# Softmax attention on one core: value products two steps behind their scores

### Which function is being tuned?

```python
qvk = (h @ Wqvk).reshape(b, s, 3, H, HD)
q, v, k = (qvk[:, :, 0], qvk[:, :, 1], qvk[:, :, 2])
scores = jnp.einsum('bshi,bthi->bsth', q, k)
scores = scores + mask[None, :, :, None]
scores = scores / math.sqrt(d)
weights = jax.nn.softmax(scores, axis=2)
wv = jnp.einsum('bsth,bthi->bshi', weights, v).reshape(b, s, d)
return wv @ Wo
```

### What does the change do?

One constant goes from 1 to 2. The value products of a step then follow the scores of the step after next; `probs` has three buffers in place of two, so that ScalarE may run on as before; the last two steps' products stand at the end. As `d_items` and VectorE's program use the same constant, the copies of `psO` go from steps 0 and 4 of a group to steps 1 and 5, and the "out" items from steps 1 and 5 to steps 2 and 6.

```diff
     NH = S // HALF
     VW = 32
-    LAG = 1
+    LAG = 2
```

### What does the profiler show before the change?

How to read it: one execution, slowest core, us unless ns; L and a number is a source line. 1 busy time by engine, 2 the same in 40 slices (tenths; PEclk the granted TensorE clock), 3 DMA queues, 4 the chain that set the end, 5 groups by cost and what they waited for, 6 DMA issues and landing times. The chain is left out here.

```text
span 2185.0 us, 28216 instructions
## 1 busy us (share of the span) xinstructions
PE 1682.9 (77%) x11077; PEld 1104.2 (51%) x11077; DVE 1489.1 (68%) x2323; ACT 829.4 (38%) x1410; POOL 533.3 (24%) x378
## 2 busy tenths in 40 slices
PE   2688877787787872753388988889889898899777
PEld 1233333333233321543177777777777777778522
DVE  3677678777867736321778888888888888887232
ACT  0154544445354560100244434444334444343222
POOL 4001100110010110474223333333333233332000
PEclk9799998999999995755699999999999999999877
DMA  2515202110310001454000000000000000000000
GB/s 84 126 40 161 44 15 77 29 22 15 82 41 19 1 1 33 106 121 99 5 5 11 11 11 10 6 11 11 11 11 6 11 11 11 6 1 1 4 19 19
DMA packets 91728, 71.41 MB, mean 33 GB/s; under 512 B 26545, under 2 KB 84274, under 8 KB 89298
## 3 DMA queue, kind: packets, MB, share of 16 engines
q1 hardware_dynamic: 85458, 64.43, 11.2%
q0 software_dynamic: 6144, 5.25, 1.6%
HBM read 45.17 MB, written 24.30 MB: 32 GB/s over the span
## 5 line engine op out<-in xcount | busy, mean ns | idle before, releaser
L527 ACT ACTIVATE probs<-psS 128x512 f32<-128x512 f32 (+3 forms) x768 | 346.2, 492 | 356.1 <-PE psS L442 351.4
L567 DVE TENSOR_REDUCE row_max<-psD 128x1 f32<-128x128 f32 (+7 forms) x512 | 367.6, 753 | 129.0 <-PE psD L362 123.4
L1054 POOL TENSOR_TENSOR feat<-feat,den 128x2048 f32<-128x2048 f32 x64 | 231.8, 3622 | 645.1 <-DVE den L1340 645.1
L361 PE MATMUL psD<-k_stack,q_stack 127*128 127x512 bf16 (+3 forms) x768 | 226.2, 352 | 95.3 <-DVE row_max L567 66.3
L333 POOL TENSOR_SCALAR_AFFINE_SELECT probs<-probs 128x512 f32<-128x512 f32 x128 | 85.1, 665 | 707.7 <-ACT probs L527 707.7
L442 PE MATMUL psS<-q_stack,k_stack 128*128 128x512 bf16 (+3 forms) x768 | 244.3, 344 | 13.5 <-ACT probs L527 10.8
L1184 PE MATMUL psD<-v,atT 128*128 128x128 f32 x1024 | 193.9, 281 | 49.6 <-DVEq L1332 46.8
L1184 PEld LDWEIGHTS psD<-v,atT 128*128 128x128 f32 x1024 | 154.6, 194 | 70.3 <-DVEq L1332 52.5
L1235 ACT ACTIVATE feat<-feat 128x2048 f32<-128x2048 f32 x64 | 122.4, 1913 | 147.2 <-DVEq L1333 146.9
L1187 PE MATMUL psD<-state,qfT 128*128 128x128 f32 x896 | 173.2, 275 | 0.0
L457 PE MATMUL psO<-probs,v_aug 128*32 128x512 f32 (+3 forms) x1536 | 170.7, 517 | 1.0 <-POOL probs L333 0.9
(11 more groups left out here) (193 smaller groups left out, 2771.1 us busy)
## 6 DMA issues: line engine op xcount, KB each, us to landing
q_stack<-q_parts SPq DMA_DIRECT2D x48, 192.0 KB
k_stack<-k_parts SPq DMA_DIRECT2D x48, 192.0 KB
y_sums<-xe SPq DMA_DIRECT2D x16, 512.0 KB, 5.9
rows<-y_sums SPq DMA_DIRECT2D x128, 64.0 KB, 1.9
q_parts<-parts SPq DMA_DIRECT2D x4, 768.0 KB, 3.7
k_parts<-parts SPq DMA_DIRECT2D x4, 768.0 KB, 3.5
x_rows<-xe SPq DMA_DIRECT2D x4, 768.0 KB, 4.0
wg<-in_L_ffn_w_gate SPq DMA_DIRECT2D x16, 192.0 KB, 2.6
```

What stands on the lines that cost most here:

```text
L361: nc.tensor.matmul(ps[:, k0:k1], q, k_stack[0:P - 1, hd, k0:k1], start=True, stop=k1 < w)
L527: nc.scalar.activation(probs[:, n % (LAG + 1), j, 0:w], psS[:, (S_.pos - 1) % 3, 0:w], ACT.Exp, scale=SCALE).then_inc(exp_done, 1)
L567: d_done(nc.vector.reduce_max(row_max[:, i:i + 1], ps[:, 0:(qt + 1) * P], AX))
L1054: nc.gpsimd.tensor_tensor(f, f, den[:, t % 2, s].unsqueeze(2).broadcast_to([P, 2 * H1, FD]), ALU.mult).then_inc(scaled, 1)
```

### What were the times without the change?

| what | value |
|---|---|
| median of 3 runs | 2186.36 us (2184.67 to 2186.76) |
| the profiled execution's own time | 2186.7 us |
| its span, first to last instruction | 2185.0 us |
| mean granted TensorE clock | 0.900 |
| TensorE matmuls busy | 1682.9 us, 77% |
| VectorE busy | 1489.1 us, 68% |
| ScalarE busy | 829.4 us, 38% |
| value products (line 457), first and last start | 99.0 and 817.7 us |
| 95 to 818 us: PE, DVE, ACT, POOL busy | 576.03, 515.70, 365.52, 85.06 us of 723 |

### Faster or slower?

Change in run time: -0.43%.

| | before | after |
|---|---|---|
| median of 11 runs | 2184.67 us (2179.65 to 2191.64) | 2174.69 us (2171.98 to 2180.08) |
| ratio, 95% interval | | 0.9957 (0.9944 to 0.9969): 9.4 us faster |
| profiled execution: its time, its span | 2186.7, 2185.0 us | 2174.25, 2172.5 us |
| mean granted TensorE clock in it | 0.900 | 0.907 |
| attention's steps, first score tile to last | 723.2 us at clock 0.94 | 708.6 us at clock 0.97 |

The profiled executions lie 12.5 us apart, the medians 10.0 us. In the trace all of the gain lies in the attention's steps, 14.6 us; what stands outside them took 2.1 us longer.

What follows compares the result with a forecast made beforehand. It took TensorE as the fullest engine in attention, VectorE close behind. About 11.5 us gained at late copies, less 6 and 1 us elsewhere, half of 5.5 us returned, plus 1 us: 3 to 4 us less, 2183 us (2173 to 2195).

Steps and rivals of the forecast that it cites:

- The longer distance between probabilities and value products: At TensorE's value products: the longer lag covers only their idle time, 1.0 us over all 1536, so about 1 us gained.
- The nine late copies: VectorE's copies behind statistics (three) or picks (six): waits of 3.15 and 2.15 us fall to about 1.2, gaining about 11.5 us.
- the copies at the other group ends: At 12 group ends without a pick, a wider row maximum precedes the copy: 0.5 us more wait each, 6 us.
- those at the other halves: Copies at the other halves, with four row maxima ahead instead of three: 1 us more wait.
- About half of that comes back as waits for row maxima: On busy VectorE, part of the remaining gain returns as waits for row maxima: half of 5.5 us.
- The sum: Whole kernel: all terms together make it some 3 to 4 us faster, 2183 us.
- The strongest way to the other side: VectorE backlog: 23 copies cost 0.7 us more each, row maxima stall; about 2197 us. Slower by over 0.2%: chance 0.22.

### Why was the prediction right in its direction and too small in its size?

The main cause of the 9.4 us is that nine of the 32 copies of the attention sums no longer queue on VectorE behind work that TensorE doesn't need at that moment: three behind the next sequence's statistics, six behind a pick of eight keys. The longer lag moved the copies by a step; the statistics now lie a step before the copy, and the picks behind it in its own step. That is shown from both sides. With one step of lag and the copies put ahead of those items, the kernel took 2168.27 us (ratio 0.9913 to the kernel before). With two steps of lag and the picks alone put back ahead of the copies, it took 2184.88 us (0.9987), and with the picks and the statistics 2193.78 us (1.0032).

- *The longer distance between probabilities and value products is worth about 1 us.* Right: TensorE's idle time ahead of the products was 1.0 us and went to 0.0, and with the copies held late, two steps of lag gained nothing.
- *The nine late copies fall to a wait of about 1.2 us each; the copies at the other group ends cost 0.5 us more, those at the other halves 0.1 us; 4.5 us less in all.* Right in kind, with both sides larger: the nine waits fell from 23.5 to 10.0 us together (to 0.98 or 1.38 us each; three of those behind a pick had been 2.48 to 2.63 us, not 2.15 us). Against that, the wait grew by 0.74 us, not 0.5 us, at eleven of the other group ends. All waits ahead of the transposes went from 40.7 to 37.6 us, 3.1 us less.
- *About half of that comes back as waits for row maxima.* At the statistics the return is there: 1.76 us of such a wait stands beside the 0.98 us for the copy. Over all steps the half is not shown: ahead of the raw scores, TensorE's waits put down to row maxima fell from 61.8 to 54.3 us and those put down to other VectorE work rose from 7.9 to 26.0 us, but the trace after lacks some matmul records, which makes waits look longer. The sum also halves 5.5 us where its own terms leave 4.5 us (11.5 less 7); halving 4.5 us and adding the 1 us gives 3.25 us, so its result stands.
- *The sum is 3 to 4 us.* Wrong; it was 9.4 us, and the measured 2174.69 us lies inside the stated range, 2173 to 2195 us, by the width of that range and not by this sum. The step that failed is the sum of waits itself: it counted a wait at its own length and had no term for TensorE's clock. After a gap of 3.15 us in the kernel before, the granted clock fell to its lower level, 1.2 of 2.4 GHz, and 512-wide score tiles behind the gap took 0.63 us where they took 0.38 us a little later; the granted clock over the attention's steps was 0.94. With the gap in two pieces (1.76 and 0.98 us) it stayed at full clock there, and over the steps it was 0.97. With throwaway matmuls in the nine waits and no copy sooner, the kernel gained 5.7 us of the 9.4 us (ratio 0.9974). So a large part of what the change gained was the clock, some six tenths by these ratios (their intervals leave room for a quarter to nearly all of it), in the head groups with statistics all of it (49.3 us filled, 49.4 us with the change, 52.3 to 52.6 us before), in those with picks the smaller part. The nine waits are not the only places where the clock fell: in each group with statistics of the kernel before it was at 0.50 twice, once at the copy's wait and once, some 24 us later, behind a wait of 2.56 us that neither the change nor the fill shortened. Behind that wait it fell in none of the three groups with the change, and in none with the fill; why is not shown.
- *The strongest way to the other side was a VectorE backlog at every copy, 2197 us.* It came in part: the 0.74 us at eleven group ends is about the cost that was feared for every copy, and the ten head groups outside the six with statistics or picks took 425.4 us where the kernel before took 416.9 us. A second trace of the changed kernel has 423.2 us there; with one step of lag and the copies put first it was 417.6 us. So the longer lag by itself cost 5.6 to 8.5 us in those ten groups. The medians of the changed kernel and of the one with the copies first, on one chip, were 2174.59 and 2168.27 us, though the intervals of their ratios to the kernel before overlap (0.9916 to 0.9964, 0.9890 to 0.9935). It was not enough to turn the result, as the six groups gained 23.1 us.

The Trainium skill, in "TensorE: Matmul & The Clock Gate", section "HAM oscillation — how this bites in real kernels", reckons the cost of time at the lower clock as that time times one half. The trace agrees roughly: with one step of lag and the copies put first, the head group with statistics ran at clock 1.00 in one sequence and at 0.93 in another of the same execution. A mean of 0.93 is 0.07 below full, so that rule of the Trainium skill makes 0.07 x 51.4 = 3.6 us of it, an estimate, and the two stretches were 48.4 and 51.4 us long, 3.0 us apart.

### What carries over to other kernels?

When a constant shifts a stage, look for what else is numbered by it: here the value products gained nothing, and the copy that moved along with them passed the items that held it up. Putting that copy ahead of unrelated work in VectorE's order, a change of a few lines, gave at least as much without the third buffer (2168.27 us, against 2174.59 us for the longer lag on the same chip). Price a long TensorE wait not by its length alone, but also by the granted clock behind it, since a wait that is broken up, or filled with work, can be worth more than the sum of waits says.

### What did the runs show of the hardware?

In the kernel before, the granted clock fell to its lower level within 1 us of the end of eight of the nine late waits (2.15 to 3.15 us long); at the ninth, of 2.15 us, it did not. Whether it fell varied for the same instructions: with the copies first, the head group with statistics kept 1.00 in sequence 0 and had 0.93 in sequences 1 and 2, at 48.4 and 51.4 us, with the copy's wait at 0.83 us in all three. Matmuls of no use cost no time here where TensorE would have waited: 44 of them took 2.63 us at full clock, the transposes behind them started 3.45 us after the score tile ahead where it had been 3.54 us, and the kernel with them was 5.7 us faster.
